# Scan stage: dt*u*B written in place in PSUM, and VectorE's C products moved ahead of the next increment

**Profile.** How to read it: one execution, slowest core, us unless ns; L and a number is a source line. 1 busy time by engine, 2 the same in 40 slices (tenths; PEclk the granted TensorE clock), 3 DMA queues, 4 the chain that set the end, 5 groups by cost and what they waited for, 6 DMA issues and landing times. The chain is left out here.

```text
span 2525.2 us, 34886 instructions
## 1 busy us (share of the span) xinstructions
PE 1953.9 (77%) x9448; PEld 1268.9 (50%) x9448; DVE 1713.7 (68%) x3410; ACT 1002.4 (40%) x2125; POOL 727.7 (29%) x500
## 2 busy tenths in 40 slices
PE   3999857777767677788699977888367999778883
PEld 2666522332222222455466656777353666567773
DVE  5666569999999998577566646555574544565554
ACT  2332255554455543676232211355242333313552
POOL 0000016454655553111000010477301110104773
PEclk9999958888898888899699985799776999857997
DMA  3000000000000000000000022111300000220115
GB/s 93 1 0 1 7 10 0 1 1 0 0 0 0 0 0 13 1 0 0 25 1 0 1 83 67 30 50 48 89 15 0 1 0 0 65 85 28 50 48 156
DMA packets 71069, 61.33 MB, mean 24 GB/s; under 512 B 16680, under 2 KB 60944, under 8 KB 70896
## 3 DMA queue, kind: packets, MB, share of 16 engines
q1 hardware_dynamic: 50336, 27.89, 4.0%
q0 software_dynamic: 12064, 28.23, 3.9%
q10 hardware_dynamic: 8592, 4.26, 0.6%
HBM read 38.46 MB, written 21.89 MB: 24 GB/s over the span
## 5 line engine op out<-in xcount | busy, mean ns | idle before, releaser
L627 DVE TENSOR_TENSOR_SCAN scan_dec<-scan_dec,scan_inc 128x1024 f32<-128x1024 f32 x128 | 358.1, 2797 | 2.7
L751 POOL TENSOR_TENSOR scan_inc<-scan_dec,scan_c_copy 128x1024 f32<-128x1024 f32 x80 | 257.5, 3229 | 223.7 <-DVE scan_dec L627 145.0
L814 PE MATMUL ps<-scan_inc,ident 128*128 128x512 f32 x512 | 293.5, 704 | 1.4 <-DVE Y L617 1.0
L806 PE MATMUL ps<-scan_bc,scan_sel 96*128 96x512 bf16 x254 | 91.0, 445 | 145.9 <-DVE scan_inc L636 130.3
L705 ACT ACTIVATE scan_dec<-scan_dt,scan_a_neg 128x1024 f32<-128x1024 f32 x126 | 144.0, 1143 | 113.0 <-POOL scan_inc L751 85.5
L814 PEld LDWEIGHTS ps<-scan_inc,ident 128*128 128x128 f32 x512 | 114.6, 225 | 109.7 <-issue 88.6
L612 DVE TENSOR_TENSOR scan_inc<-scan_dtu,ps 128x1024 f32<-128x1024 f32 x128 | 152.8, 1194 | 2.6 <-POOL scan_dtu L739 2.2
L733 POOL TENSOR_TENSOR scan_dd<-scan_z,scan_dd 128x512 f32<-128x512 f32 x16 | 25.6, 1597 | 424.6 <-DVE scan_dd L590 424.6
L806 PEld LDWEIGHTS ps<-scan_bc,scan_sel 96*128 96x128 bf16 x254 | 21.4, 107 | 234.2 <-DVE scan_inc L636 157.5
L796 PE MATMUL ps<-scan_bc,scan_sel 96*128 96x512 bf16 x256 | 90.6, 441 | 37.8 <-DVE scan_inc L612 33.3
L1880 POOL TENSOR_TENSOR attn_tp<-attn_powers,attn_feats 128x1280 f32 x14 | 32.6, 2331 | 289.0 <-PE ps L2016 289.0
(11 more groups left out here) (453 smaller groups left out, 4887.4 us busy)
## 6 DMA issues: line engine op xcount, KB each, us to landing
normalised_rows<-ffn_c_xn SPq DMA_DIRECT2D x16, 256.0 KB, 2.3
ffn_c_y_in<-expert_rows SPq DMA_DIRECT2D x16, 256.0 KB, 2.8
normalised_rows<-ffn_d_xn SPq DMA_DIRECT2D x16, 256.0 KB, 2.4
ffn_d_y_in<-expert_rows SPq DMA_DIRECT2D x16, 256.0 KB, 5.0
out_x<-X ACTq DMA_DIRECT2D x16, 256.0 KB, 5.5
ffn_c_w<-in_L_ffn_W POOLq DMA_DIRECT2D x1, 2048.0 KB, 9.8
ffn_c_w<-in_L_ffn_W POOLq DMA_DIRECT2D x8, 256.0 KB, 8.4
ffn_d_w<-in_L_ffn_W POOLq DMA_DIRECT2D x1, 2048.0 KB, 9.6
```

The costliest lines, as they stand in the source:

```text
L627: dve.tensor_tensor_scan(out=dec[:, n % RS, :], data0=dec[:, n % RS, :], data1=inc[:, n % RI, :], initial=0.0, op0=ALU.mult, op1=ALU.add). ...
L751: pool.tensor_tensor(inc[:, n % RI, :], dec[:, n % RS, :], c_copy[:, POOLED.index(n) % CB, :], ALU.mult).then_inc(out_pool, 1)
L806: last = pe.matmul(ps[:, 2 + h, :], sel[:, N + n, :], bc[0:96, u, h * BLOCK:(h + 1) * BLOCK], start=True, stop=True)
L814: last = pe.matmul(ps[:, 4 + h, :], k.ident[:], inc[:, n % RI, h * BLOCK:(h + 1) * BLOCK], start=(n == 0), stop=(n == N - 1))
```

**Timings so far.**

| what | before |
| --- | --- |
| time, median of 3 runs | 2522.24 us (2520.08 to 2523.28) |
| span of the profiled execution | 2525.2 us |
| TensorE busy / VectorE busy, whole span | 1953.9 / 1713.7 us |
| GpSimd busy / ScalarE busy, whole span | 727.7 / 1002.4 us |
| mean granted clock of TensorE | 0.869 |
| VectorE busy from 600 to 650 us | 49.74 of 50 us |

**Task.**

```python
def step(h, inp):
    dt_t, B_t, C_t, u_t = inp
    dA = jnp.exp(dt_t[..., None] * A)
    h = dA * h + (dt_t * u_t)[..., None] * B_t[:, None, :]
    y = jnp.einsum('bdn,bn->bd', h, C_t)
    return (h, y)
...
_, ys = jax.lax.scan(step, h0, xs)
return ys.transpose(1, 0, 2) + u * D_p
```

**Patch.** The increment is written over the spread B in PSUM banks 0 and 1, and the recurrence reads it from there. So TensorE's next spread of B waits for the recurrence that reads the banks (`scanned`), where before it waited for the increment (`inc_done`). VectorE's order becomes recurrence n, C product n (if not GpSimd's), pieces, increment n + 1. The buffers `inc` hold only C products now, and the wait on `summed` that guards them moves to the two C products.

```diff
@@ increment, VectorE
                     dve.wait_ge(b_done, g + 1)
-                    dve.wait_ge(summed, g + 1)
-                    dve.tensor_tensor(inc[:, n % RI, :], dtu[:, u, :], two(0), ALU.mult).then_inc(inc_done, 1)
+                    dve.tensor_tensor(two(0), dtu[:, u, :], two(0), ALU.mult).then_inc(inc_done, 1)
@@ sequence, VectorE
-                        dve.tensor_tensor_scan(out=dec[:, n % RS, :], data0=dec[:, n % RS, :], data1=inc[:, n % RI, :], initial=0.0,
+                        dve.tensor_tensor_scan(out=dec[:, n % RS, :], data0=dec[:, n % RS, :], data1=two(0), initial=0.0,
                                                op0=ALU.mult, op1=ALU.add).then_inc(scanned, 1)
+                        if n not in POOLED:
+                            dve.wait_ge(c_done, g + 1)
+                            dve.wait_ge(scanned, g + 1)
+                            dve.wait_ge(summed, g + 1)
+                            dve.tensor_tensor(inc[:, n % RI, :], dec[:, n % RS, :], two(2), ALU.mult).then_inc(out_dve, 1)
+                        if ahead:
+                            pieces(own, b + 1, 1 - u, n)
                         if n < N - 1:
                             increment(b, u, n + 1)
                         elif ahead:
                             increment(b + 1, 1 - u, 0)
-                        if n not in POOLED:
-                            dve.wait_ge(c_done, g + 1)
-                            dve.wait_ge(scanned, g + 1)
-                            dve.tensor_tensor(inc[:, n % RI, :], dec[:, n % RS, :], two(2), ALU.mult).then_inc(out_dve, 1)
-                        if ahead:
-                            pieces(own, b + 1, 1 - u, n)
@@ sequence, GpSimd
                             pool.wait_ge(scanned, g + 1)
+                            pool.wait_ge(summed, g + 1)
                             pool.tensor_tensor(inc[:, n % RI, :], dec[:, n % RS, :], c_copy[:, POOLED.index(n) % CB, :], ALU.mult).then_inc(out_pool, 1)
@@ spread_b, TensorE
-                    pe.wait_ge(inc_done, b * N + n + 1)
+                    if not (isinstance(b, int) and b * N + n == 0):
+                        pe.wait_ge(scanned, b * N + n)
```

**Forecast.** VectorE was taken to set the scan stage's time, its recurrence taking 358.1 us. Terms of -66 - 8 + 37 + 14 + 8 summed to -15 us: 2507 us predicted, range 2478 to 2532.

**After the run.** The edit cost 0.99% of the run time.

The changed kernel takes 2545.77 us (median of 4 runs, 2543.64 to 2549.01) against 2521.24 us before (now also 4 runs): ratio 1.0099, 95% interval 1.0085 to 1.0114, so 25 us slower where 15 us less were forecast. The span of the profiled execution is 2547.2 us, the mean granted clock of TensorE 0.87 (0.869 before).

What follows compares the result with a forecast made beforehand.

Steps and rivals of the forecast that it cites:

- fills VectorE's wait for the spread: Scan stage, steps where GpSimd takes the C product: a preparation piece would fill VectorE's wait of about 0.9 us.
- a lump of 8 us for the low clock: Scan stage: TensorE, busy 3.7 us of each step on average, will sometimes come late at the low clock, adding 8 us.
- strongest way to slower: Scan stage: TensorE late by 0.3 us on each of 128 steps, 38 us, without the small op's 8 us, gives 2545.
- recurrence, no exclusion with GpSimd: Scan stage on VectorE: with dt*u*B in PSUM each recurrence takes 2.28 us in place of 2.797, 66 us gained.
- 32x512 difference ahead of GpSimd: Smaller VectorE op of 2203 ns: may also get ahead of GpSimd, counted as 8 us gained.
- wait for the spread, at its reader: VectorE waits about 0.9 us for TensorE's spread of B where GpSimd takes the product and no piece fills it: 37 us.
- ops directly behind their producer: VectorE ops that now follow their own producer directly lose an estimated 14 us.
- late TensorE elsewhere: Scan stage: TensorE (accumulates 2.29 us, two pairs 1.42 a step) sometimes late at the low clock, 8 us added.
- bare recurrences: Steps with GpSimd's product and no piece filling the wait: four, two a third bare, in seven sequences; nine in the last.
- the 0.9 us assumed: VectorE's wait per unfilled step with GpSimd's product: the spread's matmul pair and an estimated 0.2 us of handover.

**Why the prediction was wrong.**

**The cause of the slower time.** The changed kernel took 2545.77 us against 2521.24 because VectorE waits 54 us in the scan stage for a small TensorE projection of the next sequence. Two parts of the diff make it together. TensorE's spread of B now waits for the end of the recurrence, and TensorE runs its matmuls in the program's order, as the trace shows step by step, so the accumulate and the dt projection that stand behind the spread in the same step also start only then; and VectorE's pieces, one of which (L585) reads that projection, now stand ahead of the next increment, so the recurrences wait with it. It came 14 times. Six of these waits, at a granted clock of 1.00 (2.4 GHz), took 2.75 or 2.76 us each; the other eight, at 0.50 to 0.61 (partly or wholly at 1.2 GHz), took 4.41 to 5.83 us. In a step with the short wait the accumulate took 1.88 and the projection 1.12 us, in one with a wait of 4.61 us they took 2.78 and 2.07. Had all 14 lasted 2.76 us they would add up to 39 us, an estimate from these figures; the other 15 us or so are the low clock's. With the projection moved one step earlier and nothing else altered, the idle time ahead of that piece fell from 54.3 to 0.5 us and the kernel took 2493.89 us, 1% faster than before. In the kernel before, the same move made no difference (ratio 1.0005), and VectorE's new order alone none either (0.9997), though it brought 14.2 us of the wait. The late spread without the new order was not run.

**The step that failed.** The forecast treated the preparation pieces as work that fills VectorE's wait for the spread, and so as a saving on steps 4, 5, 7, 10, 11 and 13. It asked how long TensorE's spread would take, but not what stands behind the spread in TensorE's queue and who reads it. On steps 5 and 11 the piece that was to fill 0.9 us waited for a matmul that the same edit had delayed, until 3.4 us after the recurrence in one step read from the trace. A late TensorE was forecast only as a lump of 8 us for the low clock, tied to no op. Of the 39 waits for the spread 34 lasted 0.70 us, so the spread itself was seldom late, while the projection came late twice in each of the seven sequences that prepare a next one.

**A number that came out by luck.** The forecast's strongest way to slower gave 2545 us, and 2545.77 us was measured. The way was another: it had TensorE 0.3 us late on each of 128 steps and no gain on the 32x512 difference. TensorE was late for one op in 14 steps, by 3.9 us on average, the difference gained 24.3 us, and with that one op queued a step earlier the kernel took 2493.89 us.

**The terms, by VectorE's busy and idle time in the stage:**

| term | forecast us | measured us | how |
| --- | --- | --- | --- |
| recurrence, no exclusion with GpSimd | -66 | -65.5 | 358.1 to 292.6 |
| 32x512 difference ahead of GpSimd | -8 | -24.3 | 35.2 to 10.9 |
| wait for the spread, at its reader | +37 | +28.0 | idle ahead of the increment, 2.6 to 30.6 |
| ops directly behind their producer | +14 | about +18 | gaps between VectorE's records ahead of the recurrence (-3.6 to +5.7) and the C product (-3.9 to +4.8) |
| late TensorE elsewhere | +8 | +4.2 | idle ahead of the V add, 0.0 to 4.2 |
| wait for the dt projection | none | +53.8 | idle ahead of L585, 0.5 to 54.3 |
| the rest | none | about +12.4 | increments +4.0, C products +0.6 busy; idle ahead of L573 and of the sums into Y +2.7; about 5 in gaps ahead of other ops |

Measured, they sum to the 26.6 us by which the time from the first recurrence to the stage's last VectorE op grew (653.4 to 680.0). The fourth row adds up, over the stage, the time from the end of one record to the start of the next; it is negative where records overlap, as they do where an op does not need the one before it (before, a recurrence of 2.28 us started at 602.04 and the increment behind it at 604.24). Its 18 us stand against an estimate of 14, for which the forecast named no row; VectorE's new order alone cost 18 us in the same gaps. The last row is what is left. Without the sixth row the change would have saved some 27 us in the stage, an estimate; with the projection moved the stage was 20.5 us shorter than before (653.4 to 632.9), since 12 us of waiting came back elsewhere, and the kernel 26 us faster (2519.57 - 2493.89). The other 5 us lie outside the stage and stay unexplained.

**What was right.** The gain and its mechanism. A recurrence with both inputs in SBUF and a GpSimd product exclude each other: 3.44 us where a GpSimd product of 2.36 us was running, 2.28 us alone. (The recurrence of 3.44 us ended 2.15 us after that product, not 2.28 as the forecast read it; the two overlap by 0.13 us.) With one input in PSUM all 128 took 2278 to 2289 ns, also in the middle of a GpSimd product. With the increment back in SBUF, and order and waits left as changed, the longest took 3945 ns, GpSimd's products went from 2415 to 3183 ns and the kernel to 2604.84 us. The page "SBUF — State Buffer" of the Trainium skill, section "Who interferes with whom", states that a VectorE instruction with two SBUF inputs contends with a GpSimd instruction that reads SBUF, that one with at most one SBUF input, outside the modes that use both ports, does not, that the port pair the two engines share is an exclusive lock, and that issue order decides who blocks; the durations here agree with each of these, to within about 0.13 us at the hand-over.

**What was mis-sized.** The small 32x512 difference gained 24.3 us in place of 8. It stands right behind a recurrence now and starts before GpSimd's next product, where before it stood behind the increment, 1.2 us later, and mostly found GpSimd at work: 683 ns against 2203 on average. VectorE's new order alone brought the same 683 ns. The wait for the spread was 0.70 us after most bare recurrences, near the 0.9 us assumed.

**What to carry to other kernels.**

When an edit makes an engine wait for a later event, and the engine runs its work in the program's order as TensorE does here, follow everything that stands behind that wait in its queue to its readers, not only the op that waits: here the late spread cost 28 us at its own reader, and a pair of matmuls two places behind it, 1.1 us at the high clock, cost nearly twice as much at theirs. Before a reordered piece is counted as filler, ask what it reads and when that is now made. Where VectorE and GpSimd both work from SBUF, compare the mean of a VectorE op with its shortest time: here that difference, 2797 against 2276 ns, was what moving one operand to PSUM gave back (65.5 us in the recurrences).

**What was not expected of the hardware.**

That the small op would show the exclusion so strongly: a 32x512 VectorE subtraction with both inputs in SBUF took up to 2.84 us where GpSimd's product was already running (2203 ns on average over 16, four of them undisturbed), and 683 ns where it started first. Then GpSimd seems to be the one that waits. In the changed kernel's timeline such a subtraction ran from 638.25 to 638.93 us, and the GpSimd product that started during it took 2.68 us in place of 2.35:

```profile
638.46 2.68 POOL L752 TENSOR_TENSOR scan_inc<-scan_dec,scan_c_copy 128x1024 f32<-128x1024 f32 x1 [1.04 <-ACT scan_c_copy L717]
```

An increment that writes PSUM in place of SBUF cost little: 1225 ns, against 1217 with the increment back in SBUF and all else as changed. The rest of the rise from the 1194 ns of the kernel before came with the order and the late spread: in SBUF, with VectorE's new order alone, it took 1207.
